# A mixture-of-experts block: the shared expert in groups of 512 tokens with the weights stationary, the routed tiles unrolled, their norm made per tile, and the weight split cut in 8

**Profile.** The page is one execution under the profiler, slowest core; times in us unless marked ns, Lnnn a source line. Parts: engine busy times, 40 slices in busy tenths (PEclk is TensorE's granted clock), DMA queues, the critical chain, the costliest instruction groups (busy, mean ns, idle before and its releaser), DMA issues.

```text
span 1057.2 us, 23994 instructions
## 1 busy us (share of the span) xinstructions
PE 947.8 (90%) x7015; PEld 765.0 (72%) x7016; DVE 691.4 (65%) x1428; ACT 469.9 (44%) x902; POOL 450.6 (43%) x611
## 2 busy tenths in 40 slices
PE   6987989999999998998979999998999959976993
PEld 5875445545455543998979999997988859866993
DVE  5887867777777773886454444446576685777563
ACT  4653457667666667783222222221222224342441
POOL 3454444444434446912667111116243350648304
PEclk9998899999999999998999999999999989997997
DMA  6777373554355351000254000002231321012211
GB/s 206 247 239 213 92 209 105 115 141 123 93 126 133 92 118 52 2 2 30 95 213 139 20 20 20 20 26 66 85 120 34 114 105 34 26 31 89 79 31 56
DMA packets 82132, 99.32 MB, mean 94 GB/s; under 512 B 12461, under 2 KB 77742, under 8 KB 81072
## 3 DMA queue, kind: packets, MB, share of 16 engines
q1 hardware_dynamic: 76048, 68.42, 23.6%
q0 software_dynamic: 6048, 30.45, 7.8%
HBM read 62.70 MB, written 36.51 MB: 94 GB/s over the span
## 4 chain that ended last, share of the span: by engine, by line
PE 68%; issue 10%; DVE 7%; SPq 5%; DMA 5%; POOL 3%; ACT 1%; POOLq 0%; DVEq 0%; ACTq 0%
PE ps L1266 23%; PE ps L1278 11%; PE ps L1186 6%; PE ps L1157 5%; PE ps L1172 5%; PE ps L1251 5%; SPq L469 3%; DVE res L1047 3%; DMA arena<-m_rows 3%; POOL arena L574 2%; PE ps L1120 2%; PE ps L1158 2%; PE ps L1283 2%; PE ps L1135 1%; DMA arena<-rows_in 1%
## 5 line engine op out<-in xcount | busy, mean ns | idle before, releaser
L908 DVE TENSOR_REDUCE negmax<-ps 128x1 f32<-128x384 f32 (+3 forms) x384 | 213.2, 598 | 70.0 <-PE ps L1158 69.4
L1266 PE MATMUL ps<-w_split,xh 128*128 (+1 forms) x1120 | 237.0, 334 | 2.9 <-DVE xl L1013 1.8
L770 ACT ACTIVATE arena<-ps 128x512 f32<-128x512 f32 (+2 forms) x384 | 178.5, 530 | 74.3 <-PE ps L1172 72.6
L1266 PEld LDWEIGHTS ps<-w_split,xh 128*128 128x128 f32 x1120 | 189.9, 194 | 5.2 <-issue 5.2
L1278 PE MATMUL ps<-w_split,hh 128*128 (+1 forms) x700 | 134.0, 290 | 33.9 <-DVE hh L1022 33.9
L1157 PE MATMUL ps<-arena 96*128 96x384 bf16 (+3 forms) x512 | 144.2, 309 | 6.3 <-issue 5.2
L1172 PE MATMUL ps<-arena 99*128 99x256 bf16 (+3 forms) x512 | 134.0, 304 | 15.5 <-DMA arena<-m_rows 14.9
L1278 PEld LDWEIGHTS ps<-w_split,hh 128*128 128x128 f32 x700 | 115.2, 198 | 35.5 <-issue 27.8
L1266 PE MATMUL ps<-w_split,xl 128*128 (+1 forms) x560 | 137.2, 327 | 0.0
L795 ACT ACTIVATE hh<-ps 128x768 fp32r<-128x768 f32 x70 | 56.9, 812 | 170.3 <-PE ps L1251 170.3
L1158 PE MATMUL ps<-mask_q,ident_bf 128*128 128x128 bf16 x512 | 105.2, 225 | 0.0
(11 more groups left out here) (164 smaller groups left out, 1763.6 us busy)
## 6 DMA issues: line engine op xcount, KB each, us to landing
arena<-qk_parts SPq DMA_DIRECT2D x384, 64.0 KB, 2.8
raw<-in_w_sets POOLq DMA_DIRECT2D x7, 2176.0 KB, 9.1
qk_parts<-arena SPq DMA_DIRECT2D x32, 384.0 KB, 2.6
arena<-in_x SPq DMA_DIRECT2D x16, 512.0 KB, 5.3
rows_rest<-template SPq DMA_DIRECT2D x8, 645.0 KB, 6.2
rows_in<-template SPq DMA_DIRECT2D x8, 640.0 KB, 3.4
arena<-rows_rest SPq DMA_DIRECT2D x38, 129.0 KB, 2.1
arena<-rows_in SPq DMA_DIRECT2D x38, 128.0 KB, 2.1
```

The costliest lines, as they stand in the source:

```text
L770: act.activation(probs[j][:, h:h + n], ps[:, 3 + t[1] % SLOTS, 0:n * w].rearrange("p (h n) -> p h n", h=n), ACT.Exp, scale=SCALE).then_inc ...
L908: v.tensor_reduce(nm[:, h:h + n, i:i + 1], ps[:, t[1] % SLOTS, 0:n * w].rearrange("p (h n) -> p h n", h=n), AX_X, ALU.max, negate=True).th ...
L1266: mm = pe.matmul(ps[:, bank + a, 0:PIECE], xp[:, k], w_split[:, bass.ds(at + low + k * UP + half * I + a * PIECE, PIECE)], start=k == 0 an ...
```

**Starting point.**

| what | value |
|---|---|
| median time of 3 runs | 1059.06 us |
| span of the profiled execution | 1057.2 us |
| TensorE matmul (PE) busy | 947.8 us, 90% |
| VectorE (DVE) busy | 691.4 us, 65% |
| ScalarE (ACT) busy | 469.9 us, 44% |
| GpSimd (POOL) busy | 450.6 us, 43% |
| mean granted TensorE clock | 0.956 of full speed |
| PE busy, 600 to 700 us (shared tiles) | 50.00 of each 50 us |
| PE busy, 820 to 880 us (routed tiles) | 47.12 of 60 us, clock 0.90 |
| PE busy, 940 to 1000 us (routed tiles) | 44.26 of 60 us, clock 0.86 |

**Task.**

```python
def swiglu(h, w1, w2, w3): return silu(h @ w1.T) * (h @ w3.T) @ w2.T
x = layernorm(x + attention(x))
shared_out = swiglu(x, sw1, sw2, sw3)
probs = sigmoid(clip(x @ router_w.T + routing_bias, -50, 50))
p, sel = top_k(probs, 1)
p = clip(p, 1e-8, 1 - 1e-8)
switched = sum over e of where(sel == e, p, 0) * swiglu(x, ew1[e], ew2[e], ew3[e])
total = clip(0.5 + p + 1e-8, 0.5, 2.0)
x = layernorm(x + 0.5 / total * shared_out + switched / total)
```

**Change tried.** The shared expert now works on 512 tokens at a time. Its weights are the stationary operand and the transposed tokens, kept from the attention stage, stream in 512 columns, so that the hidden part comes out transposed, in chunks of 128 hidden units. The last 64 units of gate and linear part share one chunk, whose weights ScalarE copies side by side into `w_tail`; the down part takes the hidden chunk as stationary operand. The routed tiles keep their scheme, with the up part in pieces of 512, 512 and 384 columns instead of four of 352, and all steps are written out without loops. Each routed tile gets its own square root, reciprocal and scaling, in place of the four scalings in `check`. Every half of a weight split is eight instructions. The second routed set is loaded only once the shared expert has ended, since its buffer now holds shared data.

```diff
-PIECE = I // 2
+PIECES = ((0, 512), (512, 1024), (1024, UP))
+CUTS = 8
...
-                    wait(sp, fx_turned, s - TT - 1)
-                    sp.dma_start(f_x[par], rows_in[bass.ds((s - TT) * P, P)]).then_inc(fx_loaded[par], 16)
...
+            for s in range(RT + 2):
+                if (n := tile_at(s, 0)) is not None:
+                    wait(sp, fx_turned, n - 1)
+                    sp.dma_start(f_x[n % 2], rows_in[n * P:(n + 1) * P]).then_inc(fx_loaded[n % 2], 16)
+                if (n := tile_at(s, 2)) is not None:
+                    if n == 0:
                         sp.wait_ge(rest_scattered, 16 * TT)
-                    wait(sp, sum_kept, t - TT - 1)
-                    sp.dma_start(f_rest[par], rows_rest[bass.ds((t - TT) * P, P)]).then_inc(f_rest_in[par], 16)
...
-                pool.tensor_tensor(w_split[:, at:at + SLOT], src, zeros[:, 0:1].broadcast_to([P, SLOT]), ALU.add
-                                   ).then_inc(split_step, 1)
+                cuts = [(i * SLOT // CUTS, (i + 1) * SLOT // CUTS) for i in range(CUTS)]
+                for a, b in cuts:
+                    some = pool.tensor_tensor(w_split[:, at + a:at + b], src[:, a:b], zeros[:, 0:1].broadcast_to([P, b - a]), ALU.add)
+                some.then_inc(split_step, 1)
                 pool.wait_ge(split_step, w + 1)
-                pool.tensor_tensor(w_split[:, at + SLOT:at + 2 * SLOT], src, w_split[:, at:at + SLOT].bitcast(F32),
-                                   ALU.subtract).then_inc(split_done, 1)
+                for a, b in cuts:
+                    some = pool.tensor_tensor(w_split[:, at + SLOT + a:at + SLOT + b], src[:, a:b],
+                                              w_split[:, at + a:at + b].bitcast(F32), ALU.subtract)
+                some.then_inc(split_done, 1)
...
             load_set(1)
-            load_set(2)
             split_set(1)
             for T in range(TT):
+                if T == TT - NT:
+                    pool.wait_ge(y_made, TT)
+                    load_set(2)
...
+            def split_group(g):
+                wait(act, s_gate, CH * g)
+                for k in range(KD):
+                    act.activation(sx_hi[:, k].rearrange("p (t n) -> p t n", t=NT), x1T[:, g * NT:(g + 1) * NT, k], ACT.Copy
+                                   ).then_inc(sx_high, 1)
...
+            def shared_chunk(g, c):
+                n = CH * g + c
+                bank, h = 2 * (n % 2), s_h[n % 2]
+                act.wait_ge(s_gate, n + 1)
+                wait(act, s_low, n - 1)
+                if c < KI - 1:
+                    act.activation(h, ps[:, bank], ACT.Silu).then_inc(s_silu, 1)
+                    act.wait_ge(s_mult, n + 1)
+                    act.activation(s_hh[:, c], h, ACT.Copy).then_inc(s_high, 1)
+                else:
+                    act.activation(h[LAST:P], ps[0:LAST, bank], ACT.Silu).then_inc(s_silu, 1)
+                    act.wait_ge(s_mult, n + 1)
+                    act.activation(s_hh[LAST:P, c], h[LAST:P], ACT.Copy).then_inc(s_high, 1)
+                    act.activation(s_hh[0:LAST, c], h[LAST:P], ACT.Copy).then_inc(s_tail, 1)
+            def routed(s):
+                if (n := tile_at(s, 0)) is not None:
+                    act.wait_ge(fx_turned, n + 1)
+                    act.activation(xh[n % 2], ps[:, 3, 0:D].rearrange("p (k n) -> p k n", k=KD), ACT.Copy
+                                   ).then_inc(fx_high, 1)
+                if (n := tile_at(s, DOWN_LAG)) is not None:
+                    act.wait_ge(h_turned, n + 1)
+                    act.activation(hh, h_banks, ACT.Copy).then_inc(h_high, 1)
+                if (n := tile_at(s, UP_LAG)) is not None:
+                    act.wait_ge(gate_up, n + 1)
+                    wait(act, h_made, n)
+                    act.activation(f_s, up_banks[:, 0:I], ACT.Silu).then_inc(silu_made, 1)
+                if (n := tile_at(s, SUM_LAG)) is not None:
+                    act.wait_ge(sum_stats2, n + 1)
+                    act.activation(std[n % 2][:], stats[n % 2][:, 7:8], ACT.Sqrt, bias=eps[:]).then_inc(fstd_made, 1)
...
+            def low_group(g):
+                for k in range(KD):
+                    v.wait_ge(sx_high, KD * g + k + 1)
+                    v.tensor_tensor(sx_lo[:, k].rearrange("p (t n) -> p t n", t=NT), x1T[:, g * NT:(g + 1) * NT, k],
+                                    sx_hi[:, k].bitcast(F32).rearrange("p (t n) -> p t n", t=NT), ALU.subtract
+                                    ).then_inc(sx_low, 1)
+            def shared_chunk(g, c):
+                n = CH * g + c
+                bank, h = 2 * (n % 2), s_h[n % 2]
+                v.wait_ge(s_silu, n + 1)
+                if c < KI - 1:
+                    v.wait_ge(s_up, n - g + 1)
+                    v.tensor_tensor(h, h, ps[:, bank + 1], ALU.mult).then_inc(s_mult, 1)
+                    v.wait_ge(s_high, n + 1)
+                    v.tensor_tensor(s_hl[:, c], h, s_hh[:, c].bitcast(F32), ALU.subtract).then_inc(s_low, 1)
+                else:
+                    v.tensor_tensor(h[LAST:P], h[LAST:P], ps[LAST:P, bank], ALU.mult).then_inc(s_mult, 1)
+                    v.wait_ge(s_high, n + 1)
+                    v.tensor_tensor(s_hh[LAST:P, c], h[LAST:P], s_hh[LAST:P, c].bitcast(F32), ALU.subtract).then_inc(s_low, 1)
...
+                    wait(v, normed, n - 1)
+                    v.scalar_tensor_tensor(total, ps[:, 6 + n % 2, 0:D], rest_[:, D:D + 1], rest_[:, 0:D], ALU.mult, ALU.add
                                            ).then_inc(y_read, 1)
...
+                old = tile_at(s, FNORM_LAG)
+                if old is not None:
+                    v.wait_ge(fstd_made, old + 1)
+                    v.reciprocal(rstd[old % 2][:], std[old % 2][:]).then_inc(frstd_made, 1)
...
+                if old is not None:
+                    v.wait_ge(frstd_made, old + 1)
+                    v.tensor_scalar(row(old), f_sum[old % 2], stats[old % 2][:, 6:7], rstd[old % 2][:],
+                                    ALU.subtract, ALU.mult).then_inc(normed, 1)
...
-            def check(a, b):
-                c = CHECKS.index(b) + 1
-                v.wait_ge(stds_made, c)
-                v.reciprocal(std_all[:, a:b], std_all[:, a:b]).then_inc(rstds_made, 1)
-                v.wait_ge(rstds_made, c)
-                for t in range(a, b):
-                    v.tensor_scalar(res[:, t, 0:D], res[:, t, 0:D], std_all[:, t:t + 1], None, ALU.mult).then_inc(normed, 1)
...
+            for g in range(B):
+                low_group(g)
+                for c in range(CH):
+                    shared_chunk(g, c)
+                    if g and c == 3:
+                        add_shared(g - 1)
+                if g == 0:
+                    choose_expert()
+                    place_tokens()
+            routed_step(0)
+            add_shared(B - 1)
+            for s in range(1, RT + FNORM_LAG):
+                routed_step(s)
...
+            def shared_up(g):
+                pe.wait_ge(sx_low, KD * (g + 1))
+                passes = ((up_hi, sx_hi), (up_lo, sx_hi), (up_hi, sx_lo))
+                tails = ((0, sx_hi), (1, sx_hi), (0, sx_lo))
+                for c in range(CH):
+                    n = CH * g + c
+                    bank = 2 * (n % 2)
+                    wait(pe, s_silu, n - 1)
+                    wait(pe, s_mult, n - 1)
+                    if n == CH + 1:
+                        pe.wait_ge(ranks_read, 1)
+                    if c < KI - 1:
+                        for a, made in ((0, s_gate), (1, s_up)):
+                            for k in range(KD):
+                                for i, (wp, xp) in enumerate(passes):
+                                    mm = pe.matmul(ps[:, bank + a], wp[:, k, a, c * P:(c + 1) * P], xp[:, k],
+                                                   start=k == 0 and i == 0, stop=k == KD - 1 and i == 2)
+                            mm.then_inc(made, 1)
+                    else:
+                        pe.wait_ge(tail_copied, 2)
+                        for k in range(KD):
+                            for i, (low, xp) in enumerate(tails):
+                                mm = pe.matmul(ps[:, bank], w_tail[:, low, k].rearrange("p a i -> p (a i)"), xp[:, k],
+                                               start=k == 0 and i == 0, stop=k == KD - 1 and i == 2)
+                        mm.then_inc(s_gate, 1)
+            def shared_down(g):
+                if g == 0:
+                    pe.wait_ge(logits_clipped, 1)
+                for k in range(KI):
+                    pe.wait_ge(s_low, CH * g + k + 1)
+                    if k == KI - 1:
+                        pe.wait_ge(s_tail, g + 1)
+                    for i in range(NT):
+                        if k == 0:
+                            wait(pe, y_read, NT * (g - 1) + i + 1)
+                        y, tok = ps[:, 4 + i, 0:D], slice(i * P, (i + 1) * P)
```

(182 more changed lines are left out.)

106 lines of the change are left out of this document (43 added, 63 removed).

**Predicted.** The prediction took TensorE to bound the expert stage, with VectorE making it wait in the routed half. Its terms, 35 + 4 + 30 + 8 - 5 = 72 us saved, gave 987 us, range 955 to 1015 us.

**After the run.** Run time went down by 9.6%.

The kernel after takes 957.31 us (median of 4 runs, 954.57 to 957.97), beside 1059.28 us before (median of 4 runs, 1058.54 to 1061.55); the ratio is 0.9041, with a 95% interval of 0.9018 to 0.9065. That is 102 us less, where 72 us were forecast.

A forecast was written before the change was run, and what follows sets the result against it.

The forecast's parts named there:

- The mechanism of the waits: Routed half: a VectorE operation waits out a GpSimd half split of 9.47 us, which explains the length of TensorE's waits.
- The term for the waits: Routed half: splits in eighths, with norms spread over the tiles, give back about 30 of 40 us of waiting.
- The shared half: Expert stage, shared half: four tiles take 22.9 us instead of 27.3 us; eight groups save about 35 us.
- The routed tile: Routed up part: goes from 3.81 to about 3.7 us, saving 4 us over 38 tiles.
- The 8 us from the shared half and the turn: Within the shared half and at the turn to the routed half: the same effect on waits gives another 8 us.
- The new costs: Expert stage: longer filling of the first group, ranking, and two 1.28 us table loads per routed tile cost 5 us.
- The way to a slower kernel: Routed half: table loads and eighths stretch each of 38 tiles by over 3 us, leaving about 1095 us.

**Why the prediction was right in direction and range, and too small.**

The main cause of the measured outcome: VectorE no longer waits out long GpSimd instructions. The kernel before, with nothing changed but its weight splits cut in eighths, took 1014.25 us, 48 us less than its 1061.86 us on the same chip; the kernel after, with the eighths alone undone, took 1004.35 us, and its expert stage 43.7 us more. Cuts and norm per tile together make about 65 of the 101 us by which the expert stage became shorter; the norm's share of it is argued from a kernel that leaves the scaling out.

The measured 957.31 us lies 2.3 us above the lower end of the range of 955 to 1015 us, so the range held only just: two gains were sized too small, and costs sized too small made up for part of that.

- **The mechanism of the waits was right, but not whole.** The forecast said that an operation of VectorE waits until the running half of a split, an instruction of up to 9.5 us, is over. In the trace before, a subtraction that takes 0.35 us alone took 8.28 us and ended 0.15 us after the GpSimd instruction. With the eighths undone in the kernel after, a scaling again ended 0.15 us after one. The Trainium skill, on the page "SBUF — State Buffer" in its section on the two separate sides, says that GpSimd and some operations of VectorE need the same port pair, which the one that starts first holds for its whole instruction while "the other fully blocks". Both traces agree, with these 0.15 us from the end of the one to the end of the other. But one operation behind one half doesn't explain the longest wait of TensorE, 15.7 us: there ten scalings in a row held VectorE for 19.06 us across both halves, 7.55 and 9.34 us long. Batches of scalings stood behind 24.7 of the 42.5 us that TensorE waited in the routed half.
- **The term for the waits was mis-sized.** It read: 30 of the 40 us of waiting in the routed half come back. The cuts alone gave 46.5 us of the expert stage, 8 us of them in the shared half, where the first routed set is split. The batches of scalings by the norm, which held VectorE ahead of its other work, are another 19.1 us: the kernel before with cuts and without these scalings took 995.85 us. The sum of TensorE's idle times is too small a measure of waits: the granted clock in the routed half was 0.93 of full speed before and 1.00 with both causes gone, and about 1770 matmuls took 273.3 us at the one and 257.7 us at the other. So 15.6 us of lower clock came on top of the 42.7 us of idle time in that half.
- **The shared half was sized right in its steady part.** Forecast was 22.9 us for four tiles in place of 27.3 us, 35 us in all; measured are 23.14 us, so 8 x 4.18 = 33 us, all on the path. The scalar and vector work did hide, but for one wait of 1.05 us.
- **The routed tile was mis-sized: 4 us were forecast, 15 us came.** The forecast counted the larger pieces of the up part only, which gave 0.07 us a tile. It overlooked that the last matmul of the down part went from 64 rows to the full 128. That matmul took the same columns, but around it TensorE lost 0.33 us; with the 64 rows put back the kernel took 973.09 us, and its expert stage 14.9 us more. The Trainium skill, on the page "TensorEngine Tiling (Array Packing)" under key properties, says that changing the tiling mode drains TensorE. The trace agrees, with starts 0.21 and 0.31 us apart around the 64-row matmul, where full ones start 0.12 us apart.
- **The 8 us from the shared half and the turn came from the shared half alone.** The forecast counted 8 us for the same effect within the shared half and at the turn to the routed half. The cuts gave 8.0 us within the shared half. At the turn TensorE didn't stand before: what the forecast took for a wait was a chain over a scatter and a read while TensorE worked on another tile. After, it stands for 3.3 us there, as the last four tiles of the shared half now end together and the second set's load runs beside their scatters. With the load moved behind the scatters the scatter landed in 2.9 instead of 8.1 us, but the read behind it took 8.8 instead of 2.1 us, and nothing was gained. That read doesn't need the scatter; it only stands behind it in SyncE's order, which no run changed.
- **The new costs were larger than the 5 us forecast** for filling the first group, ranking and table loads. Eight groups of 23.14 us make 185.1 us, and the shared half took 199.2 us: 14.1 us of filling, ranking and slower matmuls (the up parts of the first two groups took 15.6 and 16.0 us, at clocks of 0.88 and 0.86, where later ones take 13.6). In the old form with cuts and without scalings these extras were 7 us: 229.5 us from the first up matmul to the last shared down part, of which 32 tiles of 6.83 us take 218.5 us and the first routed up part 4.3 us. The two table loads per routed tile, 1.28 us each, cost nothing visible: from the turn on, TensorE's waits are 4.5 us within the first three routed tiles and 2.2 us at the last one.
- **The way to a slower kernel didn't come about.** The forecast feared that table loads and eighths stretch every routed tile by over 3 us; a tile went from 7.12 to 6.72 us. By the forecast's own terms it would have been 987 + 38 x 3 = 1101 us, not 1095.
- **How it adds up.** Cuts 46.5 us, batches of scalings 19.1 us, and the remaining 35.5 us of the 101.1 us: that is 33 us of steady shared groups and 15 us of shorter routed tiles, less some 13 us. Of these 13 us, 7 us are the added extras of the shared half. The rest, taken as what is left over, is put down to the turn, where TensorE waits for 4.5 us and the first matmuls behind ran at a clock of 0.83 (690.2 to 700 us).

**What to carry to other kernels.**

Where VectorE's short operations share the time with long GpSimd instructions, look in the timeline for one that ends with a GpSimd instruction; cutting that instruction is a change of a few lines and was the largest single part of this gain, 46.5 of 101 us. It has a price: in the kernel before the two halves of a split went from 7.45 and 9.49 us to 8.60 and 10.75 us of GpSimd's time. Count a wait of TensorE with the slower matmuls behind it, read from the granted clock. A step of the chain that is a transfer is not a wait of TensorE until the waits or the busy time say so, and moving one large load out of the way of one transfer may only put it in the way of the next.

**What the runs showed of the hardware that was not expected.**

A single matmul on 64 rows among full ones cost 0.33 us a tile more than a full one in its place; that is nearly three times the 0.12 us that a full one of the same 256 columns takes. And with all splits cut in eighths, fourteen scalings of VectorE and the GpSimd pieces still took turns, about one scaling per piece of 1.1 to 1.3 us, so a batch of them took 14.46 us: there the cuts helped less, as many operations of VectorE contended during one split.
